# Another merge order of three instruction streams, and another order of the steps in the tail

**Profiler page.** How to read it: one execution, slowest core, us unless ns; L and a number is a source line. 1 busy time by engine, 2 the same in 40 slices (tenths; PEclk the granted TensorE clock), 3 DMA queues, 4 the chain that set the end, 5 groups by cost and what they waited for, 6 DMA issues and landing times.

```text
span 236.7 us, 4134 instructions; the slowest of 8 cores (231.4 to 236.7 us)
## 1 busy us (share of the span) xinstructions
PE 198.0 (84%) x1404; PEld 125.3 (53%) x1404; DVE 150.2 (63%) x429; ACT 138.2 (58%) x306; POOL 48.9 (21%) x53
## 2 busy tenths in 40 slices
PE   6499985959659999999799676999999799978863
PEld 2255532536447766655346444775667454546453
DVE  2476677791853475899456554334555549989973
ACT  3146536296573179278975975526667654981291
POOL 2024604032142000046700233610000000006300
PEclk9979998897857999999799657699999799999995
DMA  6821319942000000033221000000000000000001
GB/s 147 269 100 44 133 64 333 307 146 47 0 3 0 1 6 0 3 140 137 79 47 44 4 2 2 0 3 3 0 1 3 0 0 0 0 3 0 3 0 46
DMA packets 5013, 12.54 MB, mean 53 GB/s; under 512 B 864, under 2 KB 1408, under 8 KB 4736
## 3 DMA queue, kind: packets, MB, share of 16 engines
q1 hardware_dynamic: 4992, 12.28, 16.1%
HBM read 6.74 MB, written 0.26 MB: 30 GB/s over the span
## 4 chain that ended last, share of the span: by engine, by line
PE 43%; DVE 26%; ACT 17%; issue 7%; DMA 3%; POOL 1%; SPq 1%; DVEq 0%; ACTq 0%
DVE MS L1290 5%; PE bank L488 5%; DVE nmax L1388 4%; PE bank L470 4%; ACT PT L1063 3%; DMA MS<-tables 3%; PE bank L531 3%; DVE heads L1581 3%; PE bank L748 3%; PE bank L455 3%; PE bank L503 3%; DVE sines L1249 2%; ACT L881 2%; PE quad L634 2%; PE quad L612 2%
## 5 line engine op out<-in xcount | busy, mean ns | idle before, releaser
L1631 POOL TENSOR_TENSOR QK<-QK,swapped 128x512 f32<-128x512 f32 x16 | 21.4, 1342 | 58.0 <-DMA swapped<-sines 57.7
L989 ACT ACTIVATE MS<-MS,fnm 128x128 f32<-128x128 f32 x64 | 24.9, 389 | 9.1 <-DVE fnm L1298 8.2
L1657 POOL TENSOR_TENSOR MS<-MS,frs 128x512 f32<-128x512 f32 x16 | 17.0, 1061 | 53.7 <-DVE frs L1301 53.7
L1290 DVE CUSTOM_DVE_ANT_0 MS<-bank,W,qn 128x128 f32<-128x128 f32 x64 | 18.7, 347 | 8.0 <-PE bank L470 7.3
L488 PE MATMUL bank<-W,MS 128*128 128x128 f32 x64 | 15.0, 377 | 8.7 <-POOL MS L1657 6.9
L1388 DVE TENSOR_REDUCE nmax<-quad 128x4 f32<-128x1024 f32 x16 | 18.8, 1215 | 2.7 <-PE quad L612 2.4
L952 ACT ACTIVATE squares<-bank 128x512 f32<-128x512 f32 x16 | 9.5, 594 | 17.6 <-DVE sines L1249 17.2
L1063 ACT ACTIVATE PT<-quad 128x1024 f32<-128x1024 f32 x16 | 15.5, 1019 | 5.6 <-PE quad L634 5.2
L470 PE MATMUL bank<-QK 64*64 64x64 f32 (+2 forms) x256 | 15.6, 297 | 3.6 <-DVEq L1297 3.5
L1305 DVE COPY squares<-bank 128x256 f32<-128x256 f32 x16 | 6.8, 425 | 18.6 <-PE bank L507 18.4
L1000 ACT ACTIVATE PP<-bank 128x512 f32<-128x512 f32 x16 | 9.5, 592 | 12.8 <-PE bank L488 12.8
(11 more groups left out here) (214 smaller groups left out, 435.9 us busy)
## 6 DMA issues: line engine op xcount, KB each, us to landing
swapped<-sines SPq DMA_DIRECT2D x32, 128.0 KB, 2.1
W<-w SPq DMA_DIRECT2D x1, 1562.0 KB, 13.7
W<-w SPq DMA_DIRECT2D x1, 1561.5 KB, 8.9
V<-V SPq DMA_DIRECT2D x8, 128.0 KB, 3.0
W<-w SPq DMA_DIRECT2D x1, 793.5 KB, 4.6
W<-w SPq DMA_DIRECT2D x1, 594.5 KB, 10.1
W<-w SPq DMA_DIRECT2D x1, 512.0 KB, 6.3
MS<-tables SPq DMA_DIRECT2D x1, 512.0 KB, 7.5
```

What stands on the lines that cost most here:

```text
L989: m = A(P, P, ACT.Exp, bias=pair_rows(fnm, b, s)[:, i:i + 1], accum_out=pair_rows(fsum, b, s)[:, i:i + 1])
L1290: dve.tensor_tensor_reduce(pair(MS, b, s)[:, c], t[:, a:a + 128], wt("band")[:, i % 2 * 128:i % 2 * 128 + 128], qn[:, 2 * b + i % 2, h:h + ...
L1631: gp.tensor_tensor(QK[:, p, :, tokens(b)], QK[:, p, :, tokens(b)], swapped[:, b, k % NSIN, :, :], ALU.add)\
L1657: gp.tensor_tensor(P, P, pair_rows(frs, b, s - 1).unsqueeze(2).to_broadcast([128, 4, 128]), ALU.mult)\
```

**Starting point.**

| | before |
|---|---|
| time, median of 2 runs | 244.18 us (239.8 and 248.56) |
| the profiled execution's own time | 238.24 us |
| its span on the slowest core | 236.7 us |
| spans of the 8 cores | 231.4 to 236.7 us |
| mean granted TensorE clock of the 8 cores | 0.894 to 0.926 |
| TensorE matmul busy | 198.0 us (84% of the span) |
| VectorE busy | 150.2 us (63%) |
| ScalarE busy | 138.2 us (58%) |
| GpSimd busy | 48.9 us (21%) |
| DMA, mean over the span | 53 GB/s |

**Reference program.**

```python
x = L0_attn_x                                   # [16, 256, 128]
xn = layernorm(x)
s = attention_16_heads(xn)                      # latent keys and values, softmax over 256 keys
g = silu(local_transformer(xn))                 # 2 layers: 8 heads with a window of 64, layernorm, gated MLP
x = x + s * g
xn = layernorm(x)
s = xn + mamba2(xn)                             # convolution, decayed state, gate z, rms norm, projection
g = silu(mixture_of_8_experts(xn))              # the 2 largest gates of each sequence
return x + s * g
```

**Patch.** Only the two lists are changed. No instruction is added or taken away, and no operand, buffer or semaphore is another.

```diff
 C_STEPS = [
     ("c_dt", 0), ("c_expert", 0), ("c_expert", 1), ("c_dt", 1), ("c_conv", 0), ("c_conv", 1), ("c_conv_bc",),
-    ("c_decay", 0), ("c_expert", 2), ("c_decay", 1), ("c_z",), ("c_mix", 0), ("c_mix", 1), ("c_expert", 3),
-    ("c_rows",), ("c_weight", 0), ("c_mix", 2), ("c_weight", 1), ("c_weight", 2), ("c_decay", 2), ("c_expert", 4),
-    ("c_decay", 3), ("c_state", 0), ("c_squares", 0), ("c_state", 1), ("c_state", 2), ("c_state", 3), ("c_mix", 3),
-    ("c_state", 4), ("c_y", 0), ("c_mix", 4), ("c_state", 5), ("c_weight", 3), ("c_state", 6), ("c_state", 7),
-    ("c_expert", 5), ("c_expert", 6), ("c_expert", 7), ("c_out", 0), ("c_y", 1), ("c_mix", 5), ("c_weight", 4),
-    ("c_weight", 5), ("c_squares", 1), ("c_mix", 6), ("c_weight", 6), ("c_mix", 7), ("c_gate",), ("c_end", 0),
-    ("c_weight", 7), ("c_rstd",), ("c_end", 1), ("c_out", 1),
+    ("c_decay", 0), ("c_expert", 2), ("c_decay", 1), ("c_z",), ("c_mix", 0), ("c_rows",), ("c_mix", 1),
+    ("c_weight", 0), ("c_weight", 1), ("c_mix", 2), ("c_weight", 2), ("c_weight", 3), ("c_decay", 2), ("c_decay", 3),
+    ("c_weight", 4), ("c_expert", 3), ("c_state", 0), ("c_state", 1), ("c_state", 2), ("c_state", 3), ("c_mix", 3),
+    ("c_expert", 4), ("c_y", 0), ("c_mix", 4), ("c_y", 1), ("c_expert", 5), ("c_state", 4), ("c_state", 5),
+    ("c_mix", 5), ("c_weight", 5), ("c_expert", 6), ("c_mix", 6), ("c_state", 6), ("c_state", 7), ("c_mix", 7),
+    ("c_squares", 0), ("c_expert", 7), ("c_out", 0), ("c_squares", 1), ("c_gate",), ("c_out", 1), ("c_weight", 6),
+    ("c_end", 0), ("c_end", 1), ("c_rstd",), ("c_weight", 7),
 ]
 MERGE = (
-    "a110a011a00a11a1101a100100a00101100101a10a01a10a011a001a010a1101a000011a1a100101101a0a1a01a0a0a1a010"
-    "ac010101"
+    "a0011a0101a1a10a001110011a100a011aa1001a01a01a10a010100a10a1a10110a110110010a00101a0a01a101a00a10a0a"
+    "0110011c"
 )
```

**Estimate beforehand.** No single engine was taken to bound the kernel; time is lost where the merged order leaves nothing ready. The terms -3.7 + 2.0 - 0.5 - 0.7 = -2.9 us, from about 239 us, gave 236 us, range 229 to 243.

**Effect.** Change in run time: -3.4%.

| | before | after |
|---|---|---|
| time, median | 239.79 us (10 runs) | 232.29 us (11 runs) |
| ratio to before, 95% interval | | 0.9658 (0.9618 to 0.9699) |
| the profiled execution's own time | 238.24 us | 231.07 us |
| its span on the slowest core | 236.7 us | 229.5 us |
| spans of the 8 cores | 231.4 to 236.7 us | 223.2 to 229.5 us |

The account below looks back on a forecast made before the run.

Parts of the forecast that it names:

- exponential steps as filling: Second local attention: exponential steps 4 and 5 move into about 7 us of TensorE idle; 60% of 6.1 us credited, -3.7 us.
- The fear that three exponentials in ScalarE's queue would add their full 5.9 us: Second local attention: exponentials 4 to 6 delay the local softmax 1.95 us each, nothing saved, 246 us; no own chance given.
- the tight place between maximum step 7 and exponential step 3: 16-head attention: one projection left between them, TensorE may stand during the 2.36 us reduction; +2.0 us together with its neighbour.
- a neighbour, from exponential step 2 to maximum step 7: 16-head attention: this gap also becomes tighter; its cost is inside the joint +2.0 us.
- the end: Weight scaling behind the streams, -0.5 us, and two waits in the VectorE-bound tail that may go, -0.7 us.
- The scaling of weights: End of the merge: moving it behind the streams takes 0.49 us off the chain, credited as -0.5 us.
- ScalarE load its tables equally often in both orders: ScalarE, whole kernel: equally many table switches in both orders, so no term in the sum.
- The tail: Stays bound by VectorE, its order changed by one swap (row scaling ahead of mix 1); two waits may go, -0.7 us.
- The wait of 0.35 us: Tail: VectorE's wait on ScalarE may go; part of the -0.7 us.
- one mixing pair of 2.35 us: Tail: the 2.35 us taken by two mixing instructions stays, no gain credited.
- The wait of 0.34 us at the end: Tail: the wait on the last output matmuls may go; part of the -0.7 us.

**Why the direction was right and the size far too small.**

The kernel became 8.2 us faster by the ratio (3.4%), 7.5 us by the medians. The main cause is not one piece but three, each of which was shown by putting it back in the changed kernel: the order of the first third of the merge (4.6 us lost without it), the exponential steps of the 16-head attention inside the second local attention (3.8 us), and the end of the merge with the tail (2.3 us). They sum to 10.7 us. By the intervals of the ratios the three losses are uncertain by 2.4, 2.1 and 1.4 us, so the 2.5 us by which the sum is more than the whole may be scatter, or the cost of the remaining moves of the middle, which no run measured alone. The pieces do not add independently: moving only the 16-head steps of the middle made the kernel 5 us slower, and moving only its local steps 12 us slower.

- **Right in direction, its size in part luck: exponential steps as filling.** The prediction took two of these steps from a stretch where TensorE was full into one with about 7 us of idle time and credited 60% of their 6.1 us, 3.7 us. Put back, 3.8 us were lost. But three steps had crossed and not two: on the slowest cores they cost 4.1 us inside the attention and saved 8.0 us behind it (4.6 and 8.0 us by the medians over the cores). The prediction also had no term for the granted clock, which is 0.86 to 0.92 over the cores in the attention with the steps and 0.82 to 0.85 without. Put back behind the attention, the steps were a chain of 1.1 us of scores and 1.95 us of exponential, as the rows of before had it. The fear that three exponentials in ScalarE's queue would add their full 5.9 us and save nothing did not come true: the attention took 4.1 us longer, and 8.0 us were saved behind it.
- **Right as a mechanism, its cost not measured alone: the tight place between maximum step 7 and exponential step 3.** TensorE does stand there, for 1.42 us on each core, since one projection does not cover the 2.36 us reduction. The prediction charged 2.0 us for it and for a neighbour, from exponential step 2 to maximum step 7, where the profile shows no wait.
- **Too small: the end.** 1.2 us were credited, 2.3 us were lost with the end put back. The scaling of weights, 0.5 us by the prediction, stood for 1.1 us between the last residual and the tail (9.2 to 8.0 us, on cores at the full clock in both); the order of the two streams' layernorms is in that figure too. The prediction had ScalarE load its tables equally often in both orders; the profiles show 17 loads before and 16 after, 1.28 us each, and the one that went belonged to that weight step. It is not in the chain of before, and its worth was not tried alone. The tail gave 41.4 to 40.2 us (medians over the cores) where 0.7 was expected. The wait of 0.35 us went, and one mixing pair of 2.35 us, which the prediction took as fixed, became 0.87 while the pair before it rose from 0.88 to 2.01. The wait of 0.34 us at the end did not go but gave way to one of 0.46 us for other matmuls.
- **The step that failed: the start had no term in the sum.** The prediction read the second layer and the tail, and passed over the new order of the first 33 steps. Putting that order back cost 4.6 us (interval of the ratio 0.9758 to 0.9941 against 0.9658), most of it before the first layer was done (102.4 against 98.7 us). Three waits were there to be read in the trace of before and of the kernel with the old start. TensorE stood 1.34 to 2.00 us at the second maximum step for VectorE's reduction of the first. One stream's value projection stood for up to 2.45 us, because its bank held scores of the other stream that VectorE reduces one step later. And the copy of the values stood behind 4.1 MB of weights on the same DMA queue: up to 15.7 us to landing in before, where a copy with a free queue takes 2.2; in before only two of eight cores stood for it, for 2.12 and 0.70 us.

How the last two hang together can be seen in a single swap in the kernel before that put the value projection one step earlier: the bank wait there fell to 1.2 to 1.3 us, and the time did not change (ratio 0.9993). TensorE then stood 1.70 us for a bank at the transposes and, on the slowest core, 2.08 us for the late copy of the other stream's values. In the changed kernel the weight loads are issued at 29.5 to 32.3 us over the cores instead of 34.8 to 38.6, the slowest value copy takes 8.0 to 12.4 us instead of 11.1 to 15.7, and none of the three waits is left. The Trainium skill ("DMA: Bandwidth & Descriptors", section "Queues, rings and completion order") says that each DMA engine consumes the descriptors of a ring in order; the trace agrees, with 15.5 us for a small copy behind the loads and 2.3 us for a free one. With only the value projection put back in the changed kernel 1.7 us were lost (an interval that still overlaps the changed kernel's), with only the third and fourth maximum steps put back 0.3 us. For the rest of the 4.6 us the traces point to the wait at the second maximum step, 1.34 us, to two waits for ScalarE to free a bank, 1.0 and 0.8 us on six of eight cores, and to the weight loads, which the old order issues later. None of these was tried alone, so their shares stay argued, not shown.

The second thing that hid the gain from a sum by stretches: work done earlier looks like a loss where it is done. By the medians over the cores the changed kernel ends the first layer 0.9 us later than before and needs 2.0 us more for the next stretch, and gets 7.5 us back behind it.

**What to carry to other kernels.**

When several in-order streams are merged, look for two things in each stretch: idle time of the engine that is full elsewhere, and the step whose bank, buffer or DMA queue is held by another stream's unfinished step. Give every changed third of the order its own term, and test it by putting that part back into the finished kernel: the same part moved alone into the old order can be worth nothing or cost more, since the next wait is just behind it. And place bulk loads so that the small copies which the compute waits for do not stand behind them; here the traces point to that, and no run moved the loads alone.

**What was unexpected of the hardware.**

A copy of 128 KB within the core took 2.2 to 3.7 us in the second layer, with no loads ahead of it, and up to 16.9 us on a queue with 4.1 MB of loads ahead of it. From the last residual to the tail cores with one order of steps took 8.0 us at a granted clock of 1.00 and 9.6 to 9.7 us at 0.82, which is more than the change of order gives there (9.2 to 8.0 us at 1.00). And the eight cores run the same program at different times: the end of the first layer lies between 93.8 and 99.5 us on the cores of one execution of before, with mean granted clocks from 0.894 to 0.926, while the later stretches agree to 0.1 to 2 us. The metric takes the slowest core, so a difference of some tenths of a per cent can be that scatter.
